# A four-layer graph network on one core: node values of the einsum layer in four matmuls, node @ b in one

**Profile.** How to read it: one execution, slowest core, us unless ns; L and a number is a source line. 1 busy time by engine, 2 the same in 40 slices (tenths; PEclk the granted TensorE clock), 3 DMA queues, 4 the chain that set the end, 5 groups by cost and what they waited for, 6 DMA issues and landing times.

```text
span 2273.4 us, 42771 instructions
## 1 busy us (share of the span) xinstructions
PE 2241.7 (99%) x13827; PEld 1983.6 (87%) x13827; DVE 1698.6 (75%) x3397; ACT 879.2 (39%) x1147; POOL 261.8 (12%) x336
## 2 busy tenths in 40 slices
PE   8999999999999999999999999999999999999998
PEld 6899998999988888888888888888888888888887
DVE  6787878988876666666667666667777777778887
ACT  5444447777730000000003444444444444443332
POOL 5000002443400000000000000000000000002221
PEclk9999999999999999999999999999999999999999
DMA  3444443545410000000102545545455554556664
GB/s 138 145 150 150 150 150 122 168 163 174 141 49 19 10 19 10 19 19 10 70 0 79 183 172 170 183 168 169 163 177 170 173 169 162 178 168 219 218 210 135
DMA packets 63052, 292.18 MB, mean 129 GB/s; under 512 B 7264, under 2 KB 20608, under 8 KB 62848
## 3 DMA queue, kind: packets, MB, share of 16 engines
q1 hardware_dynamic: 52832, 282.03, 36.9%
q10 hardware_dynamic: 10144, 9.31, 1.2%
HBM read 284.49 MB, written 6.82 MB: 128 GB/s over the span
## 4 chain that ended last, share of the span: by engine, by line
PE 92%; DVE 2%; issue 1%; DMA 1%; ACT 1%; ACTq 0%; POOL 0%; POOLq 0%; DVEq 0%
PE bank L1398 30%; PE bank L1429 27%; PE bank L1440 20%; PE bank L1425 7%; PE bank L1426 7%; PE bank L1487 1%; DVE LO L953 1%; DMA adj_top<-X 1%; PE bank L1689 0%; PE bank L1461 0%; ACT H L675 0%; DMA SHIFT<-in_be 0%; DVE RAW L945 0%; PE bank L1653 0%; PE bank L1451 0%
## 5 line engine op out<-in xcount | busy, mean ns | idle before, releaser
L1398 PE MATMUL bank<-EHI,H 128*128 128x512 f32 x1664 | 521.9, 394 | 1.3 <-DVE ACC L1260 1.0
L1260 DVE SCALAR_TENSOR_TENSOR ACC<-bank,NODE,ACC 128x256 f32<-128x256 f32 x806 | 352.3, 479 | 179.7 <-PE bank L1398 165.1
L1398 PEld LDWEIGHTS bank<-EHI,H 128*128 128x128 f32 x1664 | 312.6, 188 | 75.7 <-issue 1.4
L1440 PE MATMUL bank<-H,LO 128*128 128x256 f32 (+1 forms) x2704 | 365.9, 285 | 0.0
L1440 PEld LDWEIGHTS bank<-H,LO 128*128 128x128 f32 x2704 | 341.9, 189 | 6.2
L584 ACT ACTIVATE HI<-RAW 128x1664 fp32r<-128x1664 f32 x156 | 248.6, 1594 | 231.3 <-PE bank L1429 134.4
L1429 PE MATMUL bank<-LOW_HIGH,HI 128*128 128x512 f32 x1352 | 333.2, 395 | 2.3 <-DVE LOW_HIGH L1083 2.3
L552 POOL TENSOR_TENSOR RSTD<-VE,HALF 128x1 f32 (+1 forms) x130 | 125.2, 963 | 1814.8 <-DVE VE L999 1814.8
L1429 PE MATMUL bank<-H,HI 128*128 128x512 f32 x1352 | 332.5, 395 | 0.7 <-DVE H L1083 0.7
L1425 PE MATMUL bank<-H,HI 128*128 128x258 f32 (+1 forms) x1326 | 327.3, 287 | 1.8 <-DVE H L1130 1.3
L1398 PE MATMUL bank<-ELO,H 128*128 128x512 f32 x832 | 327.6, 394 | 0.0
(11 more groups left out here) (177 smaller groups left out, 2544.0 us busy)
## 6 DMA issues: line engine op xcount, KB each, us to landing
RAW<-in_adjb SPq DMA_DIRECT2D x156, 832.0 KB, 4.4
RAWX<-in_adjb SPq DMA_DIRECT2D x52, 832.0 KB, 4.4
RAWY<-in_adjb SPq DMA_DIRECT2D x52, 832.0 KB, 4.5
RAWZ<-in_adjb SPq DMA_DIRECT2D x52, 832.0 KB, 4.4
EW<-in_e_w SPq DMA_DIRECT2D x16, 512.0 KB, 3.5
adj_top<-X ACTq DMA_DIRECT2D x26, 128.0 KB, 6.0
XL<-adj_top SPq DMA_DIRECT2D x26, 128.0 KB, 4.1
out<-XL ACTq DMA_DIRECT2D x26, 128.0 KB, 2.4
```

The source lines that it names most:

```text
L1260: nc.vector.scalar_tensor_tensor(out=ACC[:, t, :], in0=source, scalar=column(NODE[:, t, :], 2 * i + k), in1=ACC[:, t, :], op0=ALU.mult, op ...
L1398: mm = nc.tensor.matmul(psum, lhs(l, a), rhs(r, a), start=a == 0 and i == 0, stop=a == C - 1 and i == 2)
L1440: mm = nc.tensor.matmul(pacc[s][:, 0:w], LO[:, q, j * P:(j + 1) * P], H[:, b, 0:w] if p == LAYER0 else high_part(p, b), start=False, stop= ...
```

**Old kernel.**

| | before |
|---|---|
| time, median of 3 | 2273.43 us (2272.93 to 2273.44) |
| the profiled execution's own time | 2275.19 us |
| its span | 2273.4 us |
| TensorE matmul busy | 2241.7 us (99%), 13827 instructions |
| TensorE weight load busy | 1983.6 us (87%) |
| VectorE busy | 1698.6 us (75%), 3397 instructions |
| ScalarE busy | 879.2 us (39%), 1147 instructions |
| GpSimd busy | 261.8 us (12%), 336 instructions |
| share of TensorE in the chain that ended last | 92% |

**Reference program.**

```python
# --- layer 2 ---
h = jnp.maximum(_layernorm(x, axis=-1), 0.0)
node = h @ W1                                   # (3327, 256) @ (256, 32)
hw = jnp.einsum('nc,kcf->nkf', h, W2)           # 32 matrices of 256 x 256
x2 = jnp.einsum('nk,nkf->nf', node, hw)
x2 = adj @ x2
x2 = x2 + node @ b                              # (3327, 32) @ (32, 256)
x = x + jax.nn.relu(x2)
```

**Change tried.** The high and low parts of W1 lie side by side in one buffer, 64 columns wide. For each of the two blocks of the contraction, one matmul of 64 columns gives high x high (left half) and high x low (right half), and one of 32 columns adds low x high to the left half. ScalarE copies 64 columns to NODE2, and GpSimd adds the two halves into NODE, one tile later in its own order. In LAYER2 the node values are cut: VectorE writes the high part twice and the low part once beside each other, 96 columns; after the turn they are 96 rows, multiplied in one fp32r matmul with the rows of b stacked as high, low, high. b is loaded three times and cut once.

```diff
-                    cut_product(pd[:, 0:K], lambda l, a: ht[l][:, a * P:(a + 1) * P],
-                                lambda r, a: (ENHI, ENLO)[r][:, a, :]).then_inc(dense_done, 1)
+                    nc.tensor.matmul(pd[:, 0:2 * K], HTHI[:, 0:P], ENCUT[:, 0, :, :], start=True, stop=False)
+                    for a in range(C):
+                        nc.tensor.matmul(pd[:, 0:K], HTLO[:, a * P:(a + 1) * P], ENCUT[:, a, 0, :], start=False,
+                                         stop=False, skip_group_check=True)
+                    nc.tensor.matmul(pd[:, 0:2 * K], HTHI[:, P:2 * P], ENCUT[:, 1, :, :], start=False,
+                                     stop=True).then_inc(dense_done, 1)
...
-                    nc.scalar.activation(NODE[:, k.t, :], pd[:, 0:K], ACT.Copy, scale=column(RSTD, k.t)).then_inc(
+                    if beyond(k.t):
+                        act.wait_ge(node_ready, k.t)
+                    nc.scalar.activation(NODE2[:, :], pd[:, 0:2 * K], ACT.Copy, scale=column(RSTD, k.t)).then_inc(
                         dense_kept, 1)
...
+            def node_sum(k):
+                pool.wait_ge(dense_kept, T + k.t + 1)
+                nc.gpsimd.tensor_tensor(NODE[:, k.t, :], NODE2[:, 0:K], NODE2[:, K:2 * K], ALU.add).then_inc(
+                    node_ready, 1)
...
                         nc.gpsimd.tensor_tensor(column(NMR, k.t), column(VE, k.t), PLUS[:, :], ALU.pow).then_inc(
                             sd_done, 1)
+                        if beyond(k.t):
+                            node_sum(k.prev())
                         return
...
                 tiles(pool, norm)
+                if p == LAYER1:
+                    node_sum(LAST)
...
                     nc.vector.tensor_scalar(NST[:, 0:K], NODE[:, k.t, :], column(NMR, k.t), None,
-                                            ALU.mult).then_inc(nst_ready, 1)
+                                            ALU.mult).then_inc(nst_high, 1)
+                    dve.wait_ge(nst_high, k.t + 1)
+                    nc.vector.tensor_copy(NST[:, K:2 * K], NST[:, 0:K].bitcast(F32)).then_inc(nst_again, 1)
+                    nc.vector.scalar_tensor_tensor(out=NST[:, 2 * K:3 * K], in0=NODE[:, k.t, :],
+                                                   scalar=column(NMR, k.t), in1=NST[:, 0:K].bitcast(F32),
+                                                   op0=ALU.mult, op1=ALU.subtract).then_inc(nst_ready, 1)
...
+                        pe.wait_ge(nst_again, k.t + 1)
                         pe.wait_ge(nst_ready, k.t + 1)
...
-                        nc.tensor.transpose(pnode[:, 0:P], NST[:, :], IDN[:, :]).then_inc(nt_done, 1)
+                        nc.tensor.transpose(pnode[0:3 * K, 0:P], NST[:, 0:3 * K].bitcast(F32),
+                                            IDN[:, :]).then_inc(nt_done, 1)
...
-                        nc.tensor.matmul(pacc[k.s][:, 0:F], NTT[:, :], NB[:, :], start=False, stop=False,
+                        if not beyond(k.t):
+                            pe.wait_ge(nbr_ready, 1)
+                        nc.tensor.matmul(pacc[k.s][:, 0:F], NTT[0:3 * K, :], NBR[0:3 * K, :], start=False, stop=False,
                                          skip_group_check=True)
```

More of the change, by code:

```diff
@@ L143, in build @@
         EN = sb("EN", [P, C, K])
[L144 to L147, removed]
+        ENCUT = sb("ENCUT", [P, C, 2, K], F32R)
+        NODE2 = sb("NODE2", [P, 2 * K])
+        SPARE = sb("SPARE", [P, half - (C * 2 * F + 3 * C * K + 2 * K)])
+        spare_at = early_at + 4 * (2 * C * 2 * F + 3 * F + 3 * C * K + 2 * K)
         BROW = at("BROW", [P, F], F32R, spare_at)
@@ L165, in build @@
         SUM = sb("SUM", [P, F])
+        sum2_at = -(-nc.sbuf_base // 32) * 32
         SUM2 = sb("SUM2", [P, F])
+        NBR = at("NBR", [P, F], F32R, sum2_at)
         pair_at = early_at + 4 * (C * 2 * F)
@@ L190, in build @@
                                    for i, name in enumerate(("BIAS", "GAIN", "SHIFT")))
-        NST = sb("NST", [P, P])
-        NTT = sb("NTT", [P, P])
+        NST = sb("NST", [P, P], F32R)
+        NTT = sb("NTT", [P, P], F32R)
         IDN = sb("IDN", [P, P])
@@ L230, in build @@
         const_in, w0_in, par_in = sem("const_in"), sem("w0_in"), sem("par_in")
-        nb_set, pool_set, ones_set, ident_set = sem("nb_set"), sem("pool_set"), sem("ones_set"), sem("ident_set")
+        pool_set, ones_set, ident_set = sem("pool_set"), sem("ones_set"), sem("ident_set")
         wc_done, w_hi, w_lo = sem("wc_done"), sem("w_hi"), sem("w_lo")
@@ L258, in build @@
             sem("proj_done"), sem("tanh_done"), sem("h2hi_ready"), sem("h2lo_ready"))
+        node_ready = sem("node_ready")
         dense_done, dense_kept = sem("dense_done"), sem("dense_kept")
+        nst_high, nst_again = sem("nst_high"), sem("nst_again")
+        nbr_hi, nbr_ready = sem("nbr_hi"), sem("nbr_ready")
         nst_ready, nt_done, ntt_ready = sem("nst_ready"), sem("nt_done"), sem("ntt_ready")
@@ L426, in _ @@
             sp.dma_start(*spread(BIAS, b_gcn)).then_inc(const_in, 16)
-            sp.wait_ge(nb_set, 1)
-            sp.dma_start(NB[0:K, :], e_b).then_inc(const_in, 16)
+            for i in range(3):
+                sp.dma_start(NB[i * K:(i + 1) * K, :], e_b).then_inc(const_in, 16)
             load(LAYER0, Tile(0, 1), adjb)
@@ L469, in _ @@
                     sp.dma_start(EW[:, s, :, :], e_w2[2 * g + s]).then_inc(ew_in[s], 16)
-            sp.wait_ge(dense_done, T * LAYER2)
+            sp.wait_ge(node_ready, T)
             for p in (LAYER2, LAYER3A, LAYER3B):
@@ L495, in _ @@
         def _(pool):
-            nc.gpsimd.memset(NB[:, :], 0.0).then_inc(nb_set, 1)
             nc.gpsimd.memset(IDN[:, :], 0.0).then_inc(ident_set, 1)
@@ L506, in _ @@
             pool.wait_ge(pick_set, 3)
-            nc.gpsimd.memset(NST[:, :], 0.0).then_inc(pool_set, 1)
             nc.gpsimd.memset(MINUS[:, :], -1.0).then_inc(pool_set, 1)
@@ L517, in _ @@
                 nc.gpsimd.memset(BITS[:, b:b + 1], 1 << (NBITS - 1 - b)).then_inc(bits_set, 1)
-            pool.wait_ge(pool_set, 5)
+            pool.wait_ge(pool_set, 4)
             def norm0(k):
@@ L761, in _ @@
             hi(LAYER0, first, 1)
-            act.wait_ge(const_in, 64)
-            nc.scalar.activation(ENHI[:, :, :], EN[:, :, :], ACT.Copy).then_inc(w_hi, 1)
+            act.wait_ge(const_in, 96)
+            nc.scalar.activation(ENCUT[:, :, 0, :], EN[:, :, :], ACT.Copy).then_inc(w_hi, 1)
             nc.scalar.activation(BROW[:, :], BIAS[:, :], ACT.Copy).then_inc(brow_hi, 1)
@@ L813, in into_layer2 @@
                     weights_hi(LAYER2)
+                    nc.scalar.activation(NBR[0:3 * K, :], NB[0:3 * K, :], ACT.Copy).then_inc(nbr_hi, 1)
                     act.wait_ge(lo_used, PRIME + 2 * T * LAYER2)
@@ L858, in step @@
                         act.wait_ge(nt_done, k.t + 1)
-                        nc.scalar.activation(NTT[:, :], pnode[:, 0:P], ACT.Copy).then_inc(ntt_ready, 1)
+                        nc.scalar.activation(NTT[0:3 * K, :], pnode[0:3 * K, 0:P], ACT.Copy).then_inc(ntt_ready, 1)
                     old = beyond(k.t)
@@ L1167, in _ @@
             dve.wait_ge(w_hi, 2)
-            nc.vector.tensor_tensor(ENLO[:, :, :], EN[:, :, :], ENHI[:, :, :].bitcast(F32), ALU.subtract).then_inc(w_lo, 1)
+            nc.vector.tensor_tensor(ENCUT[:, :, 1, :], EN[:, :, :], ENCUT[:, :, 0, :].bitcast(F32),
+                                    ALU.subtract).then_inc(w_lo, 1)
             weights_lo(LAYER0)
@@ L1274, in group @@
                             if begin:
-                                dve.wait_ge(dense_kept, T + t + 1)
+                                dve.wait_ge(node_ready, t + 1)
                             dve.wait_ge(ein_done, EIN_PRIME + i * T + t + 1)
@@ L1295, in into_layer2 @@
                     weights_lo(LAYER2)
+                    dve.wait_ge(nbr_hi, 1)
+                    nc.vector.tensor_tensor(NBR[K:2 * K, :], NB[K:2 * K, :], NBR[K:2 * K, :].bitcast(F32),
+                                            ALU.subtract).then_inc(nbr_ready, 1)
                     group(1, 1)
@@ L1566, in _ @@
             pe.wait_ge(ones_set, 2)
-            pe.wait_ge(const_in, 64)
+            pe.wait_ge(const_in, 96)
             def general():
```

**Predicted.** The prediction took TensorE to bound the kernel where the change acts. Savings of 5.2 us in layer 1 and 7.5 us in layer 2, less 0.5 us, gave about 12.2 us off 2273.4: 2261.2 us, range 2257.5 to 2266.5.

**Effect.** Run time stayed within half a per cent, down by 0.29%.

| | before | after |
|---|---|---|
| time, median of 7 | 2273.0 us (2270.78 to 2274.14) | 2266.22 us (2262.64 to 2271.43) |
| after / before | | 0.9971 (95%: 0.9959 to 0.9983) |
| span of the profiled execution | 2273.4 us | 2269.6 us |
| TensorE matmul busy | 2241.7 us, 13827 instr. | 2232.8 us, 13749 instr. |
| VectorE busy | 1698.6 us | 1706.8 us |

The change takes about 6.8 us off. The 78 matmul records that are gone are 2 x 26 narrow ones and 26 second passes.

A forecast was written before the change was run, and what follows sets the result against it.

The forecast's parts named there:

- Layer 1, predicted 5.2 us from two matmuls fewer per tile: Layer 1: four narrow matmuls instead of six save 0.20 us per tile, over 26 tiles about 5.2 us.
- node @ b, predicted 0.29 us per tile from two fp32 passes turned into one fp32r matmul: Layer 2: node @ b costs 0.12 us instead of 0.41, 0.29 us less per tile, 7.5 us over 26 tiles.
- All beside TensorE's path: Per tile, layer 2's two small VectorE operations and one wait, and layer 1's GpSimd addition, stay off TensorE's path.
- An estimated 0.5 us: Waits and the start of the layers: may lose 0.5 us of the saving.
- The way to slower, GpSimd's sum holding ScalarE: Layer 1: activation waiting 3.5 us per tile for GpSimd's sum sends 0.9 us x 26 to TensorE: 2284 us; slower 0.02.
- predicted terms of 5.2 and 7.5 us: Savings on TensorE over 26 tiles: 5.2 us from layer 1's narrow matmuls, 7.5 us from layer 2's node @ b.

The follow-up runs named there:

- second comparison: The changed kernel run again with no edit, against runs of the kernel before on the same chip: 2268.12 us, ratio 0.9969 (0.9959 to 0.9979).

**Why the prediction was near, and 5 us too low.**

The prediction was 2261.2 us (2257.5 to 2266.5), faster with 0.93; measured was 2266.22 us, at the upper end of the range. The main cause of the outcome is that TensorE, which bounds the kernel, got fewer matmul slots, and that about half of what that saves was given back at two places where TensorE waits for VectorE. Saved were 5.0 us in layer 1 and about 7.7 us in LAYER2; by the medians 5.9 us of these 12.7 were lost again (6.4 in a second comparison), and in the two traced executions, which kept less than the medians, 8.7 and 8.2 us, 2.7 to 3.4 us of it at the start of the einsum. That the range held the time is luck: nothing in it allowed for losses of this size, its upper end stood for a gain of 6.9 us, and the medians fell by 6.8 and, in the second comparison, 6.3 us.

- **Layer 1, predicted 5.2 us from two matmuls fewer per tile.** Right: a tile's period fell from 10.23 to 10.02 us, and the stretch from the first bias row to the einsum from 261.5 to about 256.6 us, 5.0 us, in every trace that holds this part. A 64-column matmul costs no more than a 256-column one, as was argued (0.11 us from the start of one to the next matmul, against 0.12).
- **node @ b, predicted 0.29 us per tile from two fp32 passes turned into one fp32r matmul.** Right for a tile that nothing disturbs: its period fell from 10.56 to 10.25 us, 0.31 us. The sum came out by two misses that cancel: the matmul itself gave 0.23 instead of 0.29 (1.96 to 1.73 us with the 13 behind it, so it costs 0.18 us and not 0.12), and the rest came just ahead of it, which the prediction did not have: the pair of transposes in front went from 0.22 to 0.14 us, start to start. The Trainium skill (FP8 and Floating Point Precision, TensorE Precision Notes) says that true FP32 takes four passes through the array; an estimate from four times the 0.12 us of a one-pass matmul of 256 columns is 0.48 us, and the trace had less, 0.41 us, in two records per product; the saving goes by the 0.41 us.
- **"All beside TensorE's path", the added VectorE operations of LAYER2.** This is the step that failed. They lie between a DMA landing and HTLO, the low part of the turned activations, which TensorE wants for the dense matmuls of the tile before. In tiles where X, which is spilled to memory and must have left its buffer, lands late, VectorE has no slack, though it is busy only 183.60 of 268.00 us: a mean over the stretch says nothing of the slack behind one landing. Eight of 25 tiles took 10.5 to 11.6 us instead of 10.25, and LAYER2 gave back 6.0 us in one trace and 4.8 in another (261.4 and 260.2 us, where undisturbed tiles make 255.4). With the node operations moved behind HTLO, LAYER2 took 255.7 us instead of 261.4 or 260.2, with the landings as late as before. With node @ b changed alone the kernel gained 3.4 us only.
- **"An estimated 0.5 us" for the waits and the start of the layers.** Mis-sized: the start of the einsum cost 2.7 to 3.4 us (582.1 us before, 584.8 and 585.5 after). ScalarE's cut of the second block of einsum weights stood behind the landing of LAYER2's parameters, and there was already a wait of 1.0 us for it in the kernel before. After the change that wait was 2.2 to 2.6 us, and in both traces TensorE's granted clock was 0.79 instead of 1.00 in the 8 us behind it. Moving that cut ahead of the parameters took away the wait and the slow stretch, and the einsum fell from 584.8 or 585.5 to 581.1 us, and to 580.7 us where the node operations were moved too. With layer 1's part alone the loss is there too, so the new cut of b (0.30 us) is the smaller piece; the larger is a load whose issue took 1.46 us instead of 0.49 us (1.30 to 1.75 us in the other kernels with layer 1's part and without the cut moved). Each of these long issues ended 0.3 to 0.4 us behind a packet on the DMA queue that the profile calls instruction; that the packet holds it is likely and not shown.
- **The way to slower, GpSimd's sum holding ScalarE.** It did not come: the sums took 1.5 us in the median, and ScalarE's copy of the node values waited for TensorE's matmul only, 7.9 us in 24 tiles, never for the sum.

With both moves, of the node operations and of the cut, the kernel took 2261.44 us, a ratio of 0.9939 (0.9926 to 0.9953) to before. The predicted terms of 5.2 and 7.5 us were sized right: layer 1 took 5.0 us less and LAYER2 7.0 us less in that trace (7.5 with the node operations moved alone). The einsum took 1.4 us less than before, as its own old wait went too.

**What to carry to other kernels.**

Before calling an added operation free, look for the latest event ahead of it on its engine (here a DMA landing) and the first thing behind it that the bounding engine wants (here HTLO), and take the slack from the worst tile between the two; an operation that nobody wants soon goes behind the one that is wanted. Where the bounding engine already has a small wait, everything on the chain that ends it counts in full, and a somewhat longer gap can cost as much again in clock (here 1.2 us more of waiting cost about 2.6 us). A saving on the bounding engine tightens every other chain by the same amount, so read the waits again with the new period.

**What the runs showed of the hardware.**

At the start of the einsum a gap of TensorE of 2.2 to 2.6 us was followed in all four traces that have it by a stretch at half clock (mean 0.79 over 8 us, about 3.4 us at 1.2 GHz, 30 matmuls where 36 fit). With a gap of 1.0 or 1.2 us there, or none, the clock stayed at 1.00 in all four other traces. So 1.2 us more of waiting cost about 2.6 us of einsum. The length of a gap alone does not decide, though. All eight traces have a gap of 2.7 us that ends between 75 and 77 us; around its end the clock fell in five of them and stayed at 1.00 in three, the repeat of the changed kernel among these. Here after the change, then its repeat, in the columns of the tables by stretch (the granted clock is the third number from the end):

```profile
76.00:82.00 6.00, 6.00 (x43) 6.00 (x41) 4.10 (x10) 1.04 (x1) 2.82 (x1) 0.72 0.51 173
76.00:82.00 6.00, 5.23 (x54) 5.24 (x55) 5.10 (x14) 1.48 (x1) 2.82 (x1) 1.00 0.52 153
```

The Trainium skill (TensorE: Matmul & The Clock Gate, What's actually happening) says that the throttled state is the default and that activity releases it; the traces agree so far as that, from layer 1 to the end of the last layer, the clock fell only behind the gap at the start of the einsum.

The time shown as idle before a matmul understates a wait: where 0.41 us was shown, the tile's period grew by 0.67 us.

The issue of one and the same parameter load on ScalarE's queue took 0.49 us in three traces and 1.30 to 1.75 us in the five others; in one of the three the load behind it took 1.07 us, where the others show about 0.45. In all six traces with a long issue a single packet (0.02 MB) of the DMA queue that the profile calls instruction was on its way during that issue, which ended 0.3 to 0.4 us after the packet (after the change: packet from 645.6 to 646.7 us, issue until 647.1 us). In the two without one the packet was done when the slow load's turn came: in the kernel before over 2 us ahead of the first of these issues, with node @ b changed alone as the first of them ended. No run moves that packet by itself, so that it holds the issue is likely and not shown.
